# Two-layer model kernel: the second layer's step in another order on all engines, the first layer's beta folded into the experts' table, and the channel copies moved from VectorE to ScalarE

### Which function is being tuned?

```python
x = L0_attn_x                                   # 16 x 256 tokens x 128 channels
xn = layernorm(x)
# layer 0: gated linear recurrence over time, and a mixture of 8 experts (top 2)
x = x + L0_attn(xn) + L0_ffn(xn)
#   L0_attn: s = s @ A + xt * Bp; y = s . Cp + Dp * xt; then layernorm(y + xg) * gamma + beta
#   L0_ffn:  per token sum over 2 experts of gate * (layernorm(xn + ffn_e(xn)) * egamma_e + ebeta_e)
#            (the two gates of a token are a softmax: their sum is 1)
xn = layernorm(x)
# layer 1: causal linear attention (16 heads of 8), and a low-rank gelu network
x = x + L1_attn(xn) + L1_ffn(xn)
#   L1_attn: Q, K = feature(xn @ Wq), feature(xn @ Wk); V = xn @ Wv
#            out[t] = Q[t] @ sum_{s<=t} K[s]^T V[s] / (Q[t] . sum_{s<=t} K[s] + 1e-6); out @ Wo + bo
#   L1_ffn:  gelu(xn @ U1 @ V1 + b1) @ U2 @ V2 + b2
```

### What does the change do?

- VectorE: the next group's features, denominator and first two read-outs with their folds now stand in front of the summing of the fetched rows (`summed`), which is last in the step.
- GpSimd: three groups are fetched before the first outer products (four before), the fourth after `base(2)`; each step is `roots`, four `outer` in a row, `base`, eight fetches.
- TensorE: the hidden rows of the low-rank network are taken in pairs between the cumulative sums of the next step, the projections around `combined`.
- ScalarE: evictions and low-rank work follow that order; it also adds the 1e-6 to the denominator (`guarded`, with a column `eps_sb` that GpSimd sets) and copies the channel groups (`channels`), both VectorE's before.
- The first layer's beta is added once to the eight rows of the experts' beta on GpSimd (the gates sum to 1); VectorE's eight additions to x (`shifted`) and the wait for them are gone.

```diff
--- before.py
+++ after.py
@@ -455,11 +457,13 @@
                 rows = xt(j)
                 pool.tensor_tensor(rows, rows, eb2[:, bass.ds(e, 1), :].broadcast_to([P, MQ, D]), ALU.add).then_inc(s_xb_ready, 1)
 
+            pool.wait_ge(s_w_in, 16 * 12)
+            pool.tensor_tensor(ebet, ebet, bet_bc[:, :].rearrange("p (a d) -> p a d", a=1).broadcast_to([P, E, D]), ALU.add)\
+                .then_inc(s_ebet_ready, 1)
             pool.wait_ge(s_xn_out, 64)
             pool.wait_ge(s_source_ready, 1)
             for j in range(4):
                 fetch(j)
-            pool.wait_ge(s_w_in, 16 * 12)
             pool.wait_ge(s_eid_ready, 1)
             for j in range(MTILES):
                 if j + 4 < MTILES:
@@ -520,27 +524,27 @@
                                    FE[n % 2][:, 1, cols].rearrange("p (d h a) -> p h a d", h=H, a=1).broadcast_to(shape),
                                    V[n % 2][:, cols].rearrange("p (h e a) -> p h e a", h=H, a=1).broadcast_to(shape), ALU.mult).then_inc(s_kv_ready, 1)
 
-            for t in range(TILES // 2):
-                gather(t)
-            outer(0, 0)
-            outer(0, 1)
+            def gathers(g):
+                for t in range(GT * g, GT * g + GT):
+                    gather(t)
+
+            for g in range(3):
+                gathers(g)
             roots(1, 3 * GT)
-            outer(0, 2)
+            for q in range(GT):
+                outer(0, q)
             base(2)
-            outer(0, 3)
+            gathers(3)
             for n in range(1, GROUPS):
                 m = n + 1
-                outer(n, 0)
-                outer(n, 1)
                 if m < GROUPS:
                     roots(m, 2 * GT if m + 2 < GROUPS else GT)
-                outer(n, 2)
-                outer(n, 3)
+                for q in range(GT):
+                    outer(n, q)
                 if m + 1 < GROUPS:
                     base(m + 1)
-                if n <= 4:
-                    for t in range(GT):
-                        gather(TILES // 2 + GT * (n - 1) + t)
+                if m + 2 < GROUPS:
+                    gathers(m + 2)
 
 
         @block.tensor
@@ -816,42 +820,45 @@
                     last = mm(bank[6][:, cols], attnT[:, cols], wo_sb[:, :], start=False, stop=True, skip_group_check=True)
                 last.then_inc(s_y_done, 1)
 
-            def hidden_all(n):
-
-                pe.wait_ge(s_pt_ready, n + 1)
-                for c in range(FC):
-                    hidden_rows(n, c)
-
-            def projections(n):
-
-                turned_rows(n)
-                pe.wait_ge(s_n_T, n + 1)
-                for q in range(GT):
-                    projected(n, q)
-
-            projections(0)
+            def hidden_pair(n, p):
+
+                if not p:
+                    pe.wait_ge(s_pt_ready, n + 1)
+                hidden_rows(n, 2 * p)
+                hidden_rows(n, 2 * p + 1)
+
+            turned_rows(0)
+            pe.wait_ge(s_n_T, 1)
+            for q in range(GT):
+                projected(0, q)
             low_rank(0)
-            hidden_all(0)
-            back_rank(0)
             for g in range(-1, GROUPS):
                 n, m = g + 1, g + 2
                 if g >= 0:
                     running(g, 2)
+                if n < GROUPS:
+                    hidden_pair(n, 0)
+                if g >= 0:
                     running(g, 3)
                 if n < GROUPS:
+                    hidden_pair(n, 1)
                     running(n, 0)
+                    back_rank(n)
                     running(n, 1)
                 if m < GROUPS:
-                    projections(m)
+                    turned_rows(m)
                 if g >= 0:
                     attended(g)
                 if m < GROUPS:
-                    low_rank(m)
+                    pe.wait_ge(s_n_T, m + 1)
+                    projected(m, 0)
+                    projected(m, 1)
                 if g >= 0:
                     combined(g)
                 if m < GROUPS:
-                    hidden_all(m)
-                    back_rank(m)
+                    projected(m, 2)
+                    projected(m, 3)
+                    low_rank(m)
 
 
         @block.scalar
@@ -895,6 +902,14 @@
 
                 act.wait_ge(s_rev_done, g + 1)
                 copy(xg_all[:, GT * g:GT * g + GT, :].rearrange("p q d -> p (q d)"), bank[5 + g % 2][:, :]).then_inc(s_rev_ready, 1)
+
+            def channels(g):
+
+                if g > 1:
+                    act.wait_ge(s_ssm_done, g - 1)
+                else:
+                    act.wait_ge(s_rev_ready, GROUPS)
+                copy(xc[g % 2][:, :, :], xg_all[:, :, bass.ds(CHD * g, CHD)].rearrange("p t d -> p d t")).then_inc(s_xc_ready, 1)
 
             def convolved(g, at=5, w=0):
 
@@ -949,12 +964,17 @@
                 if j in REVERSE_AFTER:
                     reversed_rows(REVERSE_AFTER[j])
                     reversed_rows(REVERSE_AFTER[j] + 1)
+                if j == 5:
+                    channels(0)
+                    channels(1)
                 if j in CONV_AFTER:
                     convolved(CONV_AFTER[j])
+                    channels(CONV_AFTER[j] + 2)
                 if j in BACK_AFTER:
                     recurred(BACK_AFTER[j])
 
             convolved(5)
+            channels(7)
             toeplitz(act, 7)
             act.wait_ge(s_o_done, MTILES)
             convolved(6, 0, 1)
@@ -993,8 +1013,11 @@
 
                 act.wait_ge(s_n_tr, n + 1)
                 copy(xnT[:, n % 2, :], bank[7][:, :]).then_inc(s_n_T, 1)
-                for q in range(GT):
-                    evicted(n, q)
+
+            def guarded(g):
+
+                act.wait_ge(s_den_ready, g + 1)
+                nc.scalar.activation(z[:, :, :], z[:, :, :], ACT.Identity, bias=eps_sb[:, 0:1]).then_inc(s_eps_added, 1)
 
             def attention_out(g):
 
@@ -1005,24 +1028,42 @@
 
                 act.wait_ge(s_u_done, n + 1)
                 copy(PT, bank[7][:, :]).then_inc(s_pt_ready, 1)
-                for c in range(FC):
+
+            def hidden_out(n, p):
+
+                for c in range(2 * p, 2 * p + 2):
                     act.wait_ge(s_a_done, 2 * GT * n + GT + c + 1)
                     nc.scalar.activation(Hf[:, c, :], bank[c % 2][:, :], ACT.Gelu_apprx_tanh, bias=fb1_sb[:, c:c + 1]).then_inc(s_a_free, 1)
+
+            def low_rank_back(n):
+
                 act.wait_ge(s_qf_done, n + 1)
                 copy(QfT[n % 2], bank[7][:, :]).then_inc(s_qf_ready, 1)
 
             rows_out(0)
+            for q in range(GT):
+                evicted(0, q)
             low_rank_out(0)
             for g in range(-1, GROUPS):
-                m = g + 2
+                n, m = g + 1, g + 2
+                if g >= 0:
+                    guarded(g)
+                if n < GROUPS:
+                    hidden_out(n, 0)
                 if m < GROUPS:
                     scaled(m)
                     if g < 0:
                         scaled_ahead(2, GT)
+                if n < GROUPS:
+                    hidden_out(n, 1)
+                    low_rank_back(n)
+                if m < GROUPS:
                     rows_out(m)
                 if g >= 0:
                     attention_out(g)
                 if m < GROUPS:
+                    for q in range(GT):
+                        evicted(m, q)
                     low_rank_out(m)
                     if m + 2 < GROUPS:
                         scaled_ahead(m + 2, 2 * GT if g < 0 else GT)
@@ -1265,15 +1306,6 @@
                 chain.wait()
                 v.tensor_tensor(h_sb[:, :, 0], hp[:, :, 0], dp1[:, :], ALU.add).then_inc(s_h_ready, 1)
 
-            def channels(g, b):
-
-                v.tensor_copy(xc[b][:, :, :], xg_all[:, :, bass.ds(CHD * g, CHD)].rearrange("p t d -> p d t")).then_inc(s_xc_ready, 1)
-
-            def shifted(g):
-
-                xs = x_all[:, GT * g:GT * g + GT, :]
-                v.tensor_tensor(xs, xs, bet_bc[:, :].rearrange("p (a d) -> p a d", a=1).broadcast_to([P, GT, D]), ALU.add).then_inc(s_bet_added, 1)
-
             one = lambda t, g, q: t[:, bass.ds(GT * g + q, 1), :].rearrange("p a d -> p (a d)")
 
             experts = {}
@@ -1317,14 +1349,11 @@
 
             dve.wait_ge(s_w_in, 16 * 12)
             dve.wait_ge(s_eid_ready, 1)
+            dve.wait_ge(s_ebet_ready, 1)
             for j in range(MTILES):
                 residual(j)
                 if not j:
                     responses()
-                if j == 6:
-                    dve.wait_ge(s_rev_ready, GROUPS)
-                    channels(0, 0)
-                    channels(1, 1)
                 if j > 3:
                     if j % 4 == 0:
                         roots(j - 4, 4)
@@ -1340,17 +1369,7 @@
                         roots(j - 2, 2)
                         scaled(j - 2)
                         scaled(j - 1)
-                if j in BACK_AFTER:
-                    g = BACK_AFTER[j]
```

(93 more changed lines are left out.)

### Where does the old version spend its time?

One profiled execution on the slowest core, in us unless ns is written; L12 is line 12 of the kernel. 1 busy time (PEld: TensorE's weight loads), 2 busy tenths in 40 slices (PEclk: granted clock), 3 DMA queues, 4 the chain that ended last, 5 costly groups with the idle time before them and its releaser, 6 DMA issues.

```text
span 564.6 us, 9203 instructions
## 1 busy us (share of the span) xinstructions
PE 468.9 (83%) x2698; PEld 330.3 (58%) x2698; DVE 397.5 (70%) x1118; ACT 263.7 (47%) x629; POOL 299.3 (53%) x283
## 2 busy tenths in 40 slices
PE   1899968999999999999741647888898989698964
PEld 1899957878988988999620313343333434333333
DVE  5998786117677888788847814987877775877582
ACT  0335754666656656666310517454626364516000
POOL 6000007645565656671017787789898989446100
PEclk9999988899999999999966659799989999979795
DMA  8992001292744773731522210001011010000000
GB/s 182 250 300 71 1 0 43 42 276 81 206 126 134 209 216 67 215 38 40 183 75 51 54 39 1 0 21 36 25 33 34 22 48 10 0 20 19 0 20 19
DMA packets 57903, 45.26 MB, mean 80 GB/s; under 512 B 9632, under 2 KB 54176, under 8 KB 57856
## 3 DMA queue, kind: packets, MB, share of 16 engines
q1 hardware_dynamic: 51248, 33.27, 20.5%
q0 software_dynamic: 4544, 9.32, 7.3%
q10 hardware_dynamic: 2064, 2.10, 1.1%
HBM read 35.17 MB, written 9.50 MB: 79 GB/s over the span
## 4 chain that ended last, share of the span: by engine, by line
PE 50%; POOL 26%; DVE 10%; issue 7%; DMA 3%; ACT 2%; SPq 1%; POOLq 0%; ACTq 0%; DVEq 0%
PE psum L708 12%; PE psum L697 12%; POOL w_sb L480 12%; POOL xg_all L519 4%; PE psum L791 4%; PE psum L560 3%; PE psum L561 3%; POOL big L519 3%; PE psum L662 2%; POOL rstd L502 2%; POOL toep L519 2%; PE psum L684 2%; PE psum L795 2%; POOL y_all L490 1%; DMA toep<-impulse_responses 1%
## 5 line engine op out<-in xcount | busy, mean ns | idle before, releaser
L447 POOL DMA_INDIRECT xt<-rows,source x62 | 61.3, 988 | 115.2 <-DVE source L1224 65.1
L480 POOL DMA_INDIRECT w_sb<-slots_out,pos x64 | 69.8, 1091 | 46.5 <-DMA slots_out<-xt 27.9
L708 PEld LDWEIGHTS psum<-w_sb,mid 128*128 128x128 f32 x624 | 75.6, 192 | 2.0
L697 PE MATMUL psum<-xT,mid 128*128 128x256 f32 x312 | 75.9, 387 | 0.7 <-ACT mid L922 0.5
L708 PE MATMUL psum<-w_sb,mid 128*128 x624 | 75.8, 275 | 0.0
L1380 DVE TENSOR_TENSOR toep<-psum,xn_all 128x1024 f32<-128x1024 f32 x32 | 38.3, 1214 | 39.2 <-PE psum L791 20.2
L933 ACT ACTIVATE mid<-psum,b_sb 128x256 f32<-128x256 f32 x156 | 61.6, 478 | 5.5 <-PE psum L697 1.6
L697 PEld LDWEIGHTS psum<-xT,mid 128*128 128x128 f32 x312 | 57.5, 195 | 7.9 <-issue 1.5
L560 PE MATMUL psum<-big 128*128 128x128 f32 (+5 forms) x224 | 46.9, 293 | 12.9 <-POOL big L405 11.9
L561 PE MATMUL psum<-big 128*128 128x128 f32 (+2 forms) x224 | 45.2, 285 | 0.0
L560 PEld LDWEIGHTS psum<-big 128*128 128x128 f32 x224 | 36.1, 203 | 13.1 <-POOL big L401 11.8
(11 more groups left out here) (211 smaller groups left out, 1011.5 us busy)
## 6 DMA issues: line engine op xcount, KB each, us to landing
big<-impulse_responses SPq DMA_DIRECT2D x4, 2048.0 KB, 11.0
toep<-impulse_responses SPq DMA_DIRECT2D x3, 2048.0 KB, 12.2
w_sb<-in_w SPq DMA_DIRECT2D x8, 512.0 KB, 8.4
slots_out<-xt SPq DMA_DIRECT2D x7, 512.0 KB, 4.0
x_all<-in_x SPq DMA_DIRECT2D x4, 512.0 KB, 6.2
rows<-xn_all SPq DMA_DIRECT2D x4, 512.0 KB, 5.7
toep<-impulse_responses ACTq DMA_DIRECT2D x1, 2048.0 KB, 8.0
out_x<-mid SPq DMA_DIRECT2D x8, 256.0 KB, 2.3
```

The costliest lines, as they stand in the source:

```text
L447: pool.indirect_dma_start(out=xt(j)[:, q, :], out_offset=None, in_=xn_dram.ap(), in_offset=bass.IndirectOffsetOnAxis(ap=source[:, MQ * j + ...
L480: pool.indirect_dma_start(out=dst[:, t, :], out_offset=None, in_=slots_out.ap(), in_offset=bass.IndirectOffsetOnAxis(ap=pos[:, k, t:t + 1] ...
L697: last = mm(bank[h][:, MW * c:MW * c + MW], w1s[:, j % 2, f:f + P], xT[:, j % 2, :], start=True, stop=True)
L708: last = mm(bank[2 + j % 2][:, P * q:P * q + P], hT[:, j % 2, c, P * q:P * q + P], w2_sb[:, bass.ds(e, 1), c, :].rearrange("p a d -> p (a ...
```

### How fast was the old version?

| | |
|---|---|
| median of 3 runs | 565.78 us (565.73 to 567.64) |
| the profiled execution's own time | 566.29 us |
| its span | 564.6 us |
| busy: TensorE, VectorE, ScalarE, GpSimd | 468.9, 397.5, 263.7, 299.3 us |
| stretch 364 to 391 us: TensorE, VectorE, ScalarE, GpSimd busy | 24.02, 20.27, 13.61, 24.34 us of 27.00 |
| stretch 541 to 565 us: TensorE, VectorE, ScalarE, GpSimd busy | 12.65, 11.20, 0.59, 0.00 us of 24.00 |
| granted TensorE clock, mean of 364 to 391 us and of 541 to 565 us | 1.00 and 0.74 of full |
| VectorE's copy of the last channel group (L1270) | begins at 288.60 us, takes 0.59 us |

### What was expected?

The second layer was taken as bound by GpSimd while rows are fetched, then by TensorE and VectorE's order. Sum: 565.8 - 10 (fetches) - 3 (tail) - 0.5 + 1 = 553 us, range 545 to 562.

### Faster or slower?

Run time went down by 4.0%.

The changed kernel takes 543.88 us, median of 4 runs (541.59 to 545.49), against 565.81 us (565.73 to 567.64) for the kernel before: a ratio of 0.9602, 95% interval 0.9561 to 0.9643. The profiled execution's span went from 564.6 to 539.8 us.

A forecast was written before the change was run, and what follows sets the result against it.

The forecast's parts named there:

- the tail: After the last fetch: TensorE's 3.83 us wait for a read-out before group 5's second half should go, 3 us gained.
- Fewer fetches ahead: Before the first outer product: 24 fetches instead of 32, first outer product near 327, roots(2) near 351 us; 10 us gained.
- the lead is carried: Four steps after roots(2): GpSimd's work stays the same, so 9 to 11 us gained earlier last to roots(6).
- The last read-out: End of the kernel: last cumulative sum read 12 to 14 us earlier than 548.80 us; about 16 us still follow.
- The first layer's part: TensorE's 8.96 us wait for VectorE's last channel copy goes, but VectorE's first sum still awaits fetched rows; about 0.5 us gained.
- copies on ScalarE: Channel copies moved from VectorE to ScalarE may cost TensorE 1 us.
- The rival: Second layer: hidden-row pairs and four outer products make engines wait, 2 us a step for eight steps, 569 us; slower 0.05.

### Why was the prediction wrong?

Forecast were 553 us (545 to 562) and a faster kernel; measured were 543.9 us. The direction was right, the size not: the sum was 9 us short. In the two profiled executions, which lie 24.8 us apart, the forecast gain of 12.5 us was 12.3 us short; 8.1 of these belong to one term, the tail, and 4.2 us to what came before it (the roots of group 6 came 13.7 us earlier, and the terms of the sum for that part give 9.5).

**The main cause of the measured outcome.** The kernel became 21.9 us faster because the orders of GpSimd, of TensorE with ScalarE, and of VectorE were changed together: they fit each other, and one old order among the new ones brings waits back. With GpSimd's old order alone put back the kernel took 561.3 us, with TensorE's and ScalarE's 564.7 us, with VectorE's 573.5 us, against 543.9 us with all three and 565.8 us with none; GpSimd's new order alone gave 563.9 us. The gain sits at two places. Between the first sum of fetched rows and the second layer norm roots it is 11.1 us: GpSimd issues 24 fetches instead of 32 first and does the roots before the outer products. Behind the roots of group 6, the last but one, it is another 11.1 us: TensorE's waits for VectorE's read-outs and for ScalarE go, and with them the stretches at a lower clock.

Step by step:

- **Fewer fetches ahead bring the first outer product to about 327 us and the roots of group 2 to about 351 us.** Right: 326.8 and 349.5 us. The reason given, fewer fetches, was half of it: with all four groups fetched ahead again, in an otherwise changed kernel, the time was 549.3 us and this stretch 7.9 us longer; with GpSimd's whole old order it was 19.0 us longer, since roots behind two outer products hold ScalarE for 19.6 us and TensorE behind it for 6.5 us.
- **GpSimd sets the four steps that follow, from the roots of group 2 to those of group 6, so the lead is carried.** Right as a number: 110.2 us before, 108.9 after. But it was argued from GpSimd's work alone, so it came out partly by luck: with GpSimd's order alone changed the four steps took 115.0 us and with TensorE's and ScalarE's order put back 119.9, because the roots then wait for ScalarE's scaling of rows, up to 2.9 us a time, which stands behind the low-rank network in ScalarE's old order.
- **The tail, from the roots of group 6 to the end, gains 3 us.** This is the step that failed, by its size: it measured 11.1 us (92.45 to 81.34). The prediction counted one wait, 3.83 us of TensorE for a read-out (VectorE's product of the cumulative sums with Q, which frees the PSUM banks), and put nothing for the others or for the clock. The rest stood in the same timeline: TensorE waits of 0.6 to 0.9 us, several in a step, for ScalarE to empty a bank, and stretches at a lower clock behind the waits. The part with the 3.83 us wait lost 3.1 us, about as forecast; the step behind it, which the prediction put at nothing, shrank from 29.2 us (TensorE busy 26.2, granted clock 0.85) to 21.8 us (busy 21.6, clock 1.00), which is 2.8 us of waits and 4.6 us of clock; the step after that lost 0.7 us. Both VectorE's order and that of TensorE and ScalarE are needed for it: with VectorE's new order and TensorE's and ScalarE's old one the tail is 90.5 us, the other way round 107.3 us, with GpSimd's old order and both new ones 81.3 us. The Trainium skill states in "TensorE: Matmul & The Clock Gate" (Part 1: The HAM clock gate) that the clock has only two states, half and full. The traces agree: four 512-column matmuls take 1.88 us in the changed kernel's back-to-back step, and 3.78 us behind the wait of 12.61 us in the kernel with GpSimd's old order.
- **The last read-out comes 12 to 14 us earlier, and what follows it stays about 16 us.** The second half is right, 15.8 us in both; the first is the same miss, 24.8 us (548.80 to 524.00).
- **The first layer's part brings about 0.5 us, as VectorE's first sum waits for fetched rows just as long; its copies on ScalarE may cost 1 us.** Right in substance: with the first layer put back the kernel took 544.4 us, with TensorE's wait of 9 us for the last channel copy back in its trace. In the kernel before the first sum shows no wait; it came just when the rows were there, and in the changed kernel it waits 4.25 us and comes 1.3 us earlier. The cost of 1 us was not seen.
- **The rival: the engines wait for each other, 2 us a step.** It did not happen in the changed kernel. It did happen with mixed orders, against the 27.6 us a step of the kernel before: 1.2 us more per step with GpSimd's order alone changed, 2.4 us more with TensorE's and ScalarE's put back, 1.1 us more with VectorE's put back; with GpSimd's put back it did not (four steps in 109.7 us).

What stays open: the trace splits the gain of one step into waits and clock, but no run here kept one without the other, so it is not shown that the clock follows from the waits alone. VectorE's new order and that of TensorE with ScalarE were not run alone on the kernel before, TensorE's and ScalarE's never apart, and the 1e-6 on ScalarE never apart from VectorE's order.

### What carries over to other kernels?

When several in-order engines hand work round a loop, price a re-ordering with all engines' programs side by side: here GpSimd's part alone was worth 1.6 us and all together 21.9 us, and leaving one part out cost 17.4 us (GpSimd's), 20.9 us (TensorE's with ScalarE's) or 29.6 us (VectorE's). To size what removed waits give, compare the engine's busy time at full clock in one step with the step's length (here 21.6 against 29.2 us; rows at the full clock give it before the change too, as the eight matmuls that take 6.71 us behind a wait and 3.60 us elsewhere), and don't count the one longest wait alone. Then ask for each wait in a program what ready work stands behind it.

### What did the runs show of the hardware that was not expected?

VectorE's instructions with two operands in SBUF get longer beside GpSimd's outer products. In the changed kernel the cumulative sum of the keys (128x512, L1410) takes 1.22 us with GpSimd fetching or idle, and up to 3.47 us beside an outer product; the multiply behind it (L1414) takes 1.03 and up to 3.29 us. Its VectorE timeline:

```profile
463.00 3.25 DVE L1414 TENSOR_TENSOR etab<-xn_all,etab 128x512 f32<-128x512 f32 x1
...
482.89 3.47 DVE L1410 TENSOR_TENSOR_SCAN etab<-scan_mask,xn_all 128x512 f32<-128x512 f32 x1
486.28 1.19 DVE L1399 TENSOR_TENSOR toep<-psum,xn_all 128x1024 f32<-128x1024 f32 x1
...
491.51 1.03 DVE L1414 TENSOR_TENSOR etab<-xn_all,etab 128x512 f32<-128x512 f32 x1
```

The read-out (L1399), with one operand in PSUM, takes its 1.2 us in the middle of four outer products. The Trainium skill says in "SBUF — State Buffer" (SBUF: two separate sides) that the two engines share a pair of ports as an exclusive lock, for which a VectorE instruction with two SBUF inputs competes with GpSimd instructions that read SBUF, and that the loser waits for the whole instruction; the 2.2 us that these instructions grow by, a little under one outer product (median 2.4 to 2.5 us), agree with it. What puts them there is VectorE's new order. Over the whole second layer they average 1.21 and 1.03 us in the kernel before, and the same with GpSimd's new order alone (1.22 and 1.03); in the changed kernel they average 1.66 and 2.15 us, and 2.62 and 2.72 us where only GpSimd's order is put back. VectorE had the time for it: it is busy 18.4 of 21.8 us in the tightest step.
